# Two convolutions behind group norms: TensorE's loop over pairs of images written out

### What is the reference?

```python
def _gn(v, G=8, eps=1e-5):
    B_, C_, H_, W_ = v.shape
    g = v.reshape(B_, G, C_ // G, H_, W_)
    m = jnp.mean(g, axis=(2, 3, 4), keepdims=True)
    s = jnp.var(g, axis=(2, 3, 4), keepdims=True)
    return ((g - m) / jnp.sqrt(s + eps)).reshape(v.shape)

# layer 0, on v = gn(x): the kernel is mixed for each image from three experts
pooled = v.mean(axis=(2, 3))
routing = softmax(pooled @ fc_w.T + fc_b, axis=1)
kernels = einsum('bn,noihw->boihw', routing, w_experts)
x = x + conv(pad(v, 1, mode='reflect'), kernels) + bias0

# layer 1, on v = gn(x): integers in the convolution, one scale for the whole batch
scale_input = max(abs(v)) / 128
q = round(clip(v / scale_input, -127, 127))
x = x + conv(q, weight_int8) * (scale_input * scale_weight) + bias1
```

### Which lines change?

TensorE's part of the first stage, a loop over pairs of images with two more images behind it, becomes sixteen images written out, in which every count of a semaphore is a constant; the two calls of `settled()` in this stage go, so that the waits stand directly ahead of the tile matmuls. The other engines keep their loops, and the second convolution keeps its own loop and its `settled()`.

```diff
                         if k == 0:
-                            pe.wait_ge(ends_in[odd], 16 * ((b - odd) // 2 + 1) if isinstance(b, int) else b * 8 + (16 - 8 * odd))
+                            pe.wait_ge(ends_in[odd], 16 * (b // 2 + 1))
                             pe.wait_ge(weights_ready, b + 1)
                             pe.wait_ge(base_ready, b + 1)
...
                         pe.wait_ge(y_done, n + (AHEAD - 1))
-                        settled()
                         if k % 2 == 0:
                             evens(k // 2, odd, 0)
                         else:
...
                             pe.wait_ge(firsts_done, 8 * n + 8)
-                            settled()
                             odds(k // 2, odd, 1)
 
-                with pe.Fori(0, B // 2 - 1) as g:
-                    image(2 * g, 0, 2)
-                    image(2 * g + 1, 1, 2)
-                image(B - 2, 0, 1)
-                image(B - 1, 1, 0)
+
+                for b in range(B):
+                    image(b, b % 2, B - 1 - b)
```

### Where does the old version spend its time?

How to read it: one execution, slowest core, us unless ns; L and a number is a source line. 1 busy time by engine, 2 the same in 40 slices (tenths; PEclk the granted TensorE clock), 3 DMA queues, 4 the chain that set the end, 5 groups by cost and what they waited for, 6 DMA issues and landing times.

```text
span 3335.0 us, 110094 instructions
## 1 busy us (share of the span) xinstructions
PE 2881.6 (86%) x46406; PEld 1079.1 (32%) x46406; DVE 2560.1 (77%) x2823; ACT 1580.6 (47%) x1057; POOL 122.2 (4%) x454
## 2 busy tenths in 40 slices
PE   2998998998998989998999968888888888888887
PEld 1333333333333333333333323333322322222222
DVE  7676666766776766775777359999998988888887
ACT  1555554554555555555555544444443333333333
POOL 0000000000000000000000000000000000000000
PEclk9999999999999999999999989999999999999999
DMA  8888888888988888888898858999999999999998
GB/s 307 302 298 278 283 301 268 293 303 269 303 307 272 300 287 270 296 286 275 302 307 270 278 194 350 425 426 410 407 403 384 381 382 382 382 381 380 380 379 332
DMA packets 194910, 1086.54 MB, mean 326 GB/s; under 512 B 29264, under 2 KB 29264, under 8 KB 96208
## 3 DMA queue, kind: packets, MB, share of 16 engines
q1 hardware_dynamic: 194512, 1080.77, 89.2%
HBM read 543.78 MB, written 536.87 MB: 324 GB/s over the span
## 4 chain that ended last, share of the span: by engine, by line
PE 53%; DMA 20%; DVE 12%; issue 10%; ACT 3%; SPq 1%; POOL 1%; DVEq 0%; ACTq 0%; POOLq 0%
PE acc L483 26%; PE acc L465 20%; DMA xs<-mid 17%; DVE xs L828 4%; PE acc L579 4%; DVE y L813 4%; ACT y L431 3%; DMA xs<-in_x 2%; DVE bn L622 2%; PE acc L594 1%; PE acc L584 1%; DVE maxs L705 1%; SPq L290 1%; POOL rstd L327 0%; ACT y L395 0%
## 5 line engine op out<-in xcount | busy, mean ns | idle before, releaser
L483 PE MATMUL acc<-xs,w 32*32 32x512 f32 x24480 | 950.5, 599 | 88.7 <-PE acc L483 49.1
L622 DVE BATCH_NORM_STATS2 bn<-xs 128x6 f32<-128x512 f32 x1024 | 630.5, 680 | 468.1 <-DMA xs<-in_x 465.8
L431 ACT ACTIVATE y<-xs,q_bias,q_scale 128x2048 f32 x256 | 536.1, 2095 | 829.1 <-DMA xs<-mid 732.8
L579 PE MATMUL acc<-xs,w 128*128 128x512 bf16 x3072 | 749.3, 395 | 151.9 <-DVE xs L828 143.1
L395 ACT ACTIVATE y<-acc,y_bias 128x2048 f32<-128x2048 f32 x256 | 503.5, 1967 | 760.3 <-PE acc L483 488.2
L465 PE MATMUL acc<-xs,w 64*32 64x512 f32 x12192 | 764.5, 609 | 27.4 <-issue 26.5
L828 DVE SCALAR_TENSOR_TENSOR xs<-acc,out_scale,xs 128x1024 f32 (+1 forms) x512 | 642.2, 1279 | 52.9 <-PE acc L594 50.5
L705 DVE TENSOR_REDUCE maxs<-squared 128x2048 f32 (+1 forms) x256 | 581.7, 2272 | 88.2 <-ACT squared L400 83.5
L483 PEld LDWEIGHTS acc<-xs,w 32*32 32x32 f32 x24480 | 402.4, 103 | 612.0 <-issue 540.4
L400 ACT ACTIVATE squared<-y,minus_mean 128x2048 f32<-128x2048 f32 x256 | 512.7, 2003 | 31.8 <-ACT y L395 5.8
L579 PEld LDWEIGHTS acc<-xs,w 128*128 128x128 bf16 x3072 | 287.3, 100 | 611.7 <-issue 304.6
(11 more groups left out here) (95 smaller groups left out, 426.4 us busy)
## 6 DMA issues: line engine op xcount, KB each, us to landing
xs<-in_x SPq DMA_DIRECT2D x256, 1028.0 KB, 7.7
xs<-mid SPq DMA_DIRECT2D x256, 1024.0 KB, 14.2
out<-xs SPq DMA_DIRECT2D x256, 1024.0 KB, 12.3
mid<-y SPq DMA_DIRECT2D x256, 512.0 KB, 5.8
mid<-y SPq DMA_DIRECT2D x256, 256.0 KB
mid<-y SPq DMA_DIRECT2D x512, 128.0 KB
ends_x<-in_ends SPq DMA_DIRECT2D x16, 257.0 KB, 9.2
squared<-in_w_int SPq DMA_DIRECT2D x1, 864.0 KB, 4.9
```

Of the source, the lines that this page charges most:

```text
L431: nc.scalar.activation(y[:, u % 2, :], xs[:, j * RING + u, 0:CW], ACT.Identity, scale=q_scale[:, bass.ds(b, 1)], bias=q_bias[:, bass.ds(b, ...
L483: made = nc.tensor.matmul(acc[quadrant(2 - 2 * (q // 2) + (h ^ t % 2)), at:at + W], w32[quadrant(r), odd, (3 + dx) * T:(4 + dx) * T], rows ...
L579: nc.tensor.matmul(acc[:, at(a)], w8[:, tap:tap + P], far(a)[:, dx:dx + W], start=(dx == 0), stop=(dx == 2))
L622: last = nc.vector.bn_stats(bn[:, odd, i * G + a, :], rows[:, a, 1:W + 1])
```

### How long did it take before?

| what | before |
|---|---|
| median of 3 runs | 3347.13 us (3332.28 to 3359.69) |
| profiled execution: its time / its span | 3336.75 us / 3335.0 us |
| TensorE matmuls busy, of the span | 2881.6 us (86%) |
| VectorE busy | 2560.1 us (77%) |
| ScalarE busy | 1580.6 us (47%) |
| even matmuls L465 / odd matmuls L483, busy | 764.5 us / 950.5 us |
| last matmul of the first stage starts / first of the second stage | 1941.27 us / 1968.37 us |
| DMA queue of the transfers, share of 16 engines | 89.2% |
| granted clock, mean | 0.974 |

### What was expected?

TensorE was taken to set the pace in the first convolution, the DMA-busy second one keeping its time. 39 us for six turns and 8 us at the odd halves' waits make 3347 - 47 = 3300 us, range 3268 to 3335.

### What happened to the run time?

Run time went down by 2.9%.

The changed kernel took 3248.64 us (3243.83 to 3260.64, four runs) against 3346.24 us before: a ratio of 0.971, 95% interval 0.967 to 0.976.

What follows compares the result with a forecast made beforehand.

Steps and rivals of the forecast that it cites:

- The turns of the loop: First convolution, TensorE: six turns back at 6.5 us each, 4.5 idle and 2 for the slower clock, 39 us saved.
- The increments between the waits and the matmuls: First convolution, waits between first and second odd halves, 41.4 us over 98, mostly drain of matmuls: 8 us saved.
- The other pauses for nothing named: First convolution, odd matmuls: 31.0 us of pauses without a name stay, as many instructions must be brought in.
- The way to a slower kernel: Waits on tile matmuls hold back weight loads, 0.3 us at 384 places: about 3423 us; slower by over 1% 0.07.
- A rival of the turns: From the shifted-loop experiment: block ends in the loop's body cost; shifting moves the time over 20 us; no chance given.

### Why the forecast had the direction and half of the size

The change took the kernel from 3346.24 to 3248.64 us. There are two causes of about the same size: the loop, about 47 us, and the increments on which TensorE's waits stood, about 48 us. The forecast had sized only the first. (Even matmuls are those of L465, odd ones those of L483; an increment here is the instruction of `settled()`, which counts up a semaphore that nobody reads.)

**The turns of the loop: right.** The forecast took 39 us for the six turns: 4.5 us of pause each, in which TensorE waits for nothing that the profile names, and 2 us for matmuls at half clock behind it. With all sixteen images written out but the increments kept, the kernel took 3295.05 us, a ratio of 0.986 (0.982 to 0.990), so the loop, with the counts that it computes, costs 47 us (34 to 61). The trace holds the parts. The branch at the end of the loop has a record of its own, here with the shortest, median and longest time in ns:

```profile
L544 PEldq COMPARE_BRANCH x7: 83/4631/6894, 289.4 to 1717.7; - x7
```

It took 4.0 to 6.9 us at each of the six turns that go back, and 0.08 us at the seventh, which goes on. The pauses of the matmuls at the turns sum to 29.0 us. In the first convolution the clock stood at half for 61.4 us before, against 23.9 us in that kernel; at half the pace some half of the 37.5 us between is lost, 19 us. With a loop over four images, which turns back twice, 3320.3 us were measured, between the two; its branch took 5.7 and 6.1 us where it goes back. By that kernel a turn is worth some 5 us, by the kernel without a loop some 8 us; what the computed counts add to the turns stays open. The Trainium skill, "Runtime: NRT & Kernel Launch", section "Instruction fetch mechanics", says that a taken branch breaks the sequential prefetch of instructions, and that it stalls on the load of its target where the target lies outside the two pages of instructions held. The trace agrees: before the image at 774.75 us, one block of instructions began to load at 767.12 us; the branch began at 770.13 us; another block began to load at 771.62 us and landed at 772.80 us, the branch ended at 774.16 us, and TensorE went on at 774.75 us.

**The increments between the waits and the matmuls: the step that failed.** The forecast gave them 8 us, for the waits between the first and the second half of a chunk's odd matmuls, where TensorE waits for its own results; it took these waits for mostly the drain of matmuls and looked for their cost nowhere else. They were worth about 48 us: a ratio of 0.986 with them against 0.971 without, in kernels that are otherwise the same. The part that the forecast meant was there and of its size: the typical wait at a second half went from 0.45 to 0.36 us, and those waits from 47.4 to 38.3 us in sum between these two kernels. The larger part was elsewhere. Pauses of about 1 us at the even matmuls, 23.2 us in sum, fell to 0.2 us, and the even matmuls were busy for 719.6 us instead of 737.5. The clock is not the reason: it stood at half for 23.9 us with the increments and for 27.3 us without. Most of these 18 us may belong to the pauses: an even matmul lasts 0.59 us and the next starts about 0.06 us behind it (96 in 5.4 us), so TensorE still counts as busy for the first 0.53 us or so of a pause; 26 pauses make 14 us by this estimate. The three parts are 50 us; 14 us more of busy odd matmuls and of waits for other engines in the changed kernel leave the 36 us by which the first convolution of these two profiled executions differs.

The cause is where the wait is placed. In the first convolution of the kernel before, 384 records of increments carry a wait; in the changed kernel 384 records of weight loads do, ahead of the first matmul of a half. Increments at the 128 second halves alone took 3281.28 us, with 20.8 us of pauses at the even matmuls; increments at the starts of the 256 chunks alone, where the wait is mostly met early, took 3250.56 us, with 4.7 us. All 384 increments moved one line up, so that the weight load carries the wait again, took 3263.39 us, with 2.6 us. So it isn't the number of instructions. It is that at the second halves, where TensorE stops for its own results, the stop is at an instruction by itself and not at a weight load. The Trainium skill, "Perfetto Trace Analysis", section "Per-engine timelines", has the matching picture: an instruction of the sequencer alone (the part of the engine that decodes instructions and hands them on) waits for its semaphore in the sequencer, while a TensorE instruction waits in a queue and the sequencer goes on to the next. The trace agrees: at the second halves, increments behind the wait ended 0.02 us before the first weight load of the half (median of 128, all images written out), and increments ahead of the wait 1.36 us before it. So the sequencer is really held in the first case and runs ahead in the second. That the held sequencer makes the next block of instructions late is argued from two things: the pauses end 1.2 to 1.6 us after a block has landed, and they come back when the stop is put on an increment. The step between stays open: by the next even half, 3.4 us later, increments there ended 0.93 us ahead of the weight load (median) with increments at the second halves and without.

**The other pauses for nothing named: half right.** The forecast said that they stay, as all instructions must still be brought in. At the odd matmuls they did (38.2 us before, 43.0 after). At the even ones they went, though 294 blocks were loaded after and 307 before. Nor did the blocks land elsewhere: in the changed kernel 138 of them landed so that even matmuls were running 1.4 us later, and no pause followed; with the increments kept it was 126, and 20 of these led to a pause. The forecast had listed the pauses of the odd matmuls, and of the even ones only those at the turns; the other 26 us at the even matmuls stood in the same trace and in no term of the sum.

**The way to a slower kernel: wrong.** It was that waits on the tile matmuls would hold back their weight loads by 0.3 us at each of 384 places. The waits do stand on the weight loads now, and those at the second halves became shorter instead, from 49.1 to 38.3 us in sum.

**A rival of the turns: not borne out.** It was that the place where the blocks of instructions end in the loop's body costs, and not the turn. 128 more instructions ahead of the loop, which shift its body by half a block, left the time where it was (1.001, 0.998 to 1.003), although the pauses moved. Other shifts were not run.

### What carries over to other kernels?

A pause that the profile gives to "issue" can be held against the landing times of the instruction queue; where they go together, look at what keeps the sequencer from reading ahead: a turn of a loop, or a wait that stands on an instruction of its own. A wait that really stops TensorE was better carried by its own instruction here, by about 30 us at 128 places; an extra instruction that must be near cost nothing clear of noise when put ahead of the wait. Sum such pauses for all the lines of a stage, not only for the places that the change names.

### What was not expected of the hardware?

- An increment that takes 51 ns in the trace cost about 0.23 us at each of 128 places (30 us / 128), most of it not at its own place but as pauses at later matmuls.
- One turn of the loop cost between 5 us (21 us / 4) and 8 us (47 us / 6), of which 4.8 us are the pause itself (29.0 us / 6). The branch that goes back took 4.0 to 6.9 us, the one that goes on 0.08 us.
- An instruction behind a wait that really stops TensorE ended 0.02 us before the next weight load, the same instruction ahead of that wait 1.36 us before it.
- Even in a program without branches, TensorE waited in 51 pauses over 0.3 us, 39.5 us in sum, during 290 loads of instruction blocks; none stood at even matmuls (96 records in 5.4 us), all at the faster odd ones (96 records in 3.4 us).
